# Products without use on TensorE in the waits of a four-layer mixed attention kernel

## The edit

A helper issues `n` bf16 products of the identity by the identity repeated four times (128 rows, 512 columns), without a semaphore, into a PSUM bank that nobody reads before it is overwritten. It is called at the places below: in each norm (3, 1 and 7 products), ahead of the load, after the product of each addition (4, or 8 with a gate), ahead of and after the picking of heads, after every chunk of an attention's lead (1, in the cross attention 2, in the top attention 3), at the ends of attentions, and in the expert stages. Nothing else is changed.

```diff
+    def idle_products(pe, n, bank):
+        for _ in range(n):
+            pe.matmul(ps[:, bank, :], ident16[:, :], ident16[:, :].unsqueeze(1).to_broadcast([P, 4, P]), start=True, stop=True)
...
@@ Norm.tensor
                 pe.matmul(self.mean[b], mean_w[:, :], x[:, self.cols[b]], start=True, stop=True) \
                     .then_inc(self.mean_ready, 1)
+            idle_products(pe, 3, 7)
             for b in range(PAIR):
                 pe.wait_ge(self.squared, b + 1)
...
                 mm.then_inc(self.var_ready, 1)
+            idle_products(pe, 1, 7)
             for b in range(PAIR):
                 pe.wait_ge(self.inverted, b + 1)
...
                 mm.then_inc(self.spread, 1)
+            idle_products(pe, 7, 7)
@@ load_pair
+                idle_products(pe, 12, 7)
                 pe.wait_ge(loaded, 16)
@@ add_to_x
                 mm.then_inc(product_ready, 1)
+                idle_products(pe, 4 if gate is None else 8, 7)
                 if norm:
                     pe.wait_ge(added, 1)
@@ feed_forward
                 if norm:
+                    idle_products(pe, 4, 7)
                     pe.wait_ge(added, 1)
@@ project_heads
+                if rope or not tokens_only:
+                    idle_products(pe, 12, pick_banks[0])
                 for i in range(len(picks)):
+                    if i == HEADS and not rope:
+                        idle_products(pe, 5, 0)
                     pick(i)
+                idle_products(pe, 4, 2 if rope and tokens_only else 1)
@@ attention
                 for c in range(lead):
                     phase_a(c)
+                    idle_products(pe, 2 if cross else 1, 6)
...
                 mm.then_inc(all_turned, 1)
+                idle_products(pe, 4, 1)
@@ top_attention
                 for c in range(lead):
                     phase_a(c)
+                    idle_products(pe, 3, 6)
...
                 mm.then_inc(all_turned, 1)
+                idle_products(pe, 8, 1)
@@ route_and_expand
                     mm.then_inc(product_ready, 1)
+                idle_products(pe, 10, 7)
@@ mix_experts
+                idle_products(pe, 6, 7)
                 pe.wait_ge(mixed, 2)
                 pe.matmul(ps[:, 4, :], w("0out"), tmp_a[:, :], start=True, stop=True).then_inc(out_ready, 1)
+                idle_products(pe, 6, 7)
                 pe.wait_ge(added, 1)
```

## What the kernel has to compute

```python
x = L0(x, cond, ctx)   # layer norm, attention over ctx as 1601 prototypes, 3 routed experts, gate
x = L1(x, ctx, cond)   # self attention, cross attention to ctx, gelu feed-forward (16 heads of 8)
x = L2(x, cond, ctx)   # the same with rotary positions
x = L3(x, cond, ctx)   # window attention (64 wide), cross attention over the 16 best keys, swiglu

xn = ada_ln(x, t_emb, ...)
x = x + mha(xn, xn, xn, ...)          # scores / sqrt(8), softmax, weighted values, output product
x = x + mha(x, u, u, ...)             # 256 queries against 1601 context keys
xn = ada_ln(x, t_emb, ...)
x = x + gelu(xn @ ffn_w1 + b1) @ ffn_w2 + b2
```

## Baseline

| | |
|---|---|
| time, median of 3 runs | 2396.84 us (2396.52 to 2397.12) |
| profiled execution | 2405.59 us, span 2403.6 us |
| mean granted TensorE clock | 0.865 |
| TensorE matmuls busy | 2033.8 us (85%), 14750 instructions |
| VectorE busy | 1576.3 us (66%) |
| ScalarE busy | 1309.9 us (54%) |
| GpSimd busy | 137.1 us (6%) |

### Its profile

The page is one execution under the profiler, slowest core; times in us unless marked ns, Lnnn a source line. Parts: engine busy times, 40 slices in busy tenths (PEclk is TensorE's granted clock), DMA queues, the critical chain, the costliest instruction groups (busy, mean ns, idle before and its releaser), DMA issues. The chain is left out here.

```text
span 2403.6 us, 40177 instructions
## 1 busy us (share of the span) xinstructions
PE 2033.8 (85%) x14750; PEld 939.8 (39%) x14750; DVE 1576.3 (66%) x4767; ACT 1309.9 (54%) x2668; POOL 137.1 (6%) x131
## 2 busy tenths in 40 slices
PE   7987999787998867889778879987889988688887
PEld 5533344443444422333344424443434434233333
DVE  5255875466772569999533658845577715799995
ACT  1334477442775535888413436763537655268784
POOL 1003000031000100000000120000300002000000
PEclk9878899896998767999879879997979988679888
DMA  3001220002210020110010031100022000101100
GB/s 155 1 1 29 51 48 2 28 17 47 39 26 1 7 42 6 27 32 17 2 38 0 1 60 33 35 2 28 17 47 48 17 1 18 31 17 22 27 17 6
DMA packets 14333, 62.68 MB, mean 26 GB/s; under 512 B 5665, under 2 KB 5793, under 8 KB 11041
## 3 DMA queue, kind: packets, MB, share of 16 engines
q1 hardware_dynamic: 14112, 59.86, 11.8%
HBM read 14.47 MB, written 0.52 MB: 6 GB/s over the span
## 5 line engine op out<-in xcount | busy, mean ns | idle before, releaser
L1001 DVE TENSOR_REDUCE maxima<-ps 128x1 f32<-128x801 f32 (+3 forms) x656 | 583.3, 920 | 145.7 <-PE ps L854 98.8
L1133 ACT ACTIVATE shared<-ps 128x512 f32<-128x512 f32 (+1 forms) x960 | 521.3, 597 | 214.9 <-PE ps L901 212.9
L1359 DVE MAX8 ctx<-ps 128x8 f32<-128x100 f32 (+1 forms) x2048 | 379.6, 250 | 27.2 <-PE ps L1254 26.5
L1487 ACT ACTIVATE shared<-ps 128x512 f32<-128x512 f32 (+1 forms) x416 | 247.3, 601 | 67.4 <-PE ps L1290 50.3
L920 PE MATMUL ps<-shared,values 128*32 128x256 f32 (+1 forms) x3328 | 269.4, 396 | 0.0
L1254 PE MATMUL ps<-k_room,q_stack 96*128 96x400 bf16 (+1 forms) x512 | 181.9, 381 | 80.3 <-DVE ctx L1359 78.2
L901 PE MATMUL ps<-q_stack,k_room 99*128 99x256 bf16 (+1 forms) x1504 | 241.6, 284 | 1.9 <-ACT shared L1133 1.3
L854 PE MATMUL ps<-k_room,q_stack 96*128 96x512 bf16 (+2 forms) x768 | 214.1, 372 | 21.9 <-DVE maxima L1001 13.4
L1474 ACT ACTIVATE shared<-ps 128x512 bf16<-128x512 f32 (+1 forms) x344 | 206.0, 599 | 35.2 <-PE ps L1281 34.8
L901 PEld LDWEIGHTS ps<-q_stack,k_room 99*128 99x128 bf16 (+1 forms) x1504 | 115.1, 101 | 181.2 <-ACT shared L1133 110.7
L1281 PE MATMUL ps<-q_stack,k_room 99*128 99x256 bf16 (+1 forms) x832 | 172.2, 293 | 7.3 <-DVE shared L1436 6.9
(11 more groups left out here) (253 smaller groups left out, 2694.5 us busy)
## 6 DMA issues: line engine op xcount, KB each, us to landing
k_room<-k_room SPq DMA_DIRECT2D x80, 300.2 KB
k_room<-k_parts SPq DMA_DIRECT2D x120, 100.1 KB
weights<-in_weights SPq DMA_DIRECT2D x1, 5187.0 KB, 17.4
shared<-shared SPq DMA_DIRECT2D x16, 300.2 KB
ctx<-in_ctx SPq DMA_DIRECT2D x2, 1601.0 KB, 6.9
shared<-in_rope SPq DMA_DIRECT2D x2, 1601.0 KB, 6.6
q_stack<-neg_rows SPq DMA_DIRECT2D x192, 3.0 KB
shared<-k_parts SPq DMA_DIRECT2D x24, 100.1 KB
```

The source lines that it names most:

```text
L1001: dve.tensor_reduce(dst, src, AX.X, ALU.max).then_inc(max_done, 1)
L1133: e = act.activation(probs[n % 4][0:rows, 2 * hp:2 * hp + 2, :], src, ACT.Exp, scale=SCALE)
L1359: m = dve.max(candidates[:, u % 2, r, at:at + 8], ps[:, n % 3, k:QUARTERS[quarter][1]:pieces])
L1487: act.activation(probs[n % 4][0:rows, 2 * hp:2 * hp + 2, :], src, ACT.Exp, scale=SCALE) \
```

## Timing with the edit

Change in run time: -1.8%.

The kernel takes 2356.99 us (2350.97 to 2357.46, four executions) where the kernel before takes 2396.98 us. The ratio is 0.982, with a 95% interval of 0.980 to 0.984: 40 us faster, clear of noise. A second series of the same kernel gave 2354.73 us against 2403.22 us, 0.979 (0.977 to 0.981).

A forecast was written before the change was run, and what follows sets the result against it. Bound by a changing engine, with TensorE's clock falling between stages; 41 us gain a pair, less a quarter 31, less 4 cost, net 27 to 30, about 60 in all: 2337 us, range 2288 to 2382.

The forecast's parts named there:

- The slower outcome: Clock doesn't rise, products take 0.5 us each; 84 lead chunks lose 0.8 us, 18 norms 2 us: 2497 us, chance 0.09.
- the quarter taken off for stretches without products: Taken off 41 us a pair, leaving 31, for stretches where the clock still falls: unit ends inside attentions, steady top attention.
- Norms and additions: Some 9 norms and additions a pair gain 1 to 2 us each, 14 us a pair.
- Nine wide projections and feed-forward stretches: Nine such stretches a pair, no longer starting at a low clock, gain about 1.7 us each, 15 us a pair.
- The starts behind four long leads: TensorE's work following four long leads a pair gains about 3 us each, 12 us a pair.
- the cross lead lost nothing at 0.50: A cross attention's lead runs at clock 0.50 but is VectorE's (2.00 of 2.00 us busy), so nothing is lost there.
- The cost of products that outlast their wait: Some 20 places overrun the wait by a few tenths, and first products meet a low clock: 4 us a pair.

## Review

### Why the prediction was right, and which of its terms were not

**The main cause.** The kernel is 40 us faster (0.982) because TensorE's clock no longer falls in the chains of small dependent pieces, above all in the norms: 12 norms went from 100.1 to 82.8 us and the 6 that stand ahead of a feed-forward, four of them measured with it, from 77.4 to 63.0, 31.7 us together. The same 1060 products with 16 columns in place of 512, at the same places, gave 1.002 and a mean granted clock of 0.863, as before the change: the gain hangs on the work that fills the waits and the clock that goes with it, not on instructions or their order. The Trainium skill says of this, in "TensorE: Matmul & The Clock Gate", under "What's actually happening": "the default state is throttled, and activity releases the throttle". The trace agrees: 0.50 in most of a cross attention's lead before, where TensorE waited between chunks, and 1.00 in the same lead with products in these waits.

**The direction and the range held.** The forecast was 2337 us in 2288 to 2382; 2356.99 was measured, two thirds of the forecast gain of 60 us. The slower outcome, with a clock that would not rise and products that outlast VectorE in the leads, did not come: the cross lead runs at 1.00 and its chunks are not later but earlier (two chunks in 1.80 us, 1.93 before). The sum itself gives 27 us a pair (31 of gain less 4 of cost), 54 in all; the forecast went by 30 and 60. Two of its terms, taken up below, were together 17 to 20 us a pair too high, and the quarter taken off for stretches without products, 10 us, made up half of that: that the sum came so near is in part luck.

**Norms and additions, priced at 14 us a pair: right.** Norms and the feed-forwards behind four of them gave 15.9 us a pair, of which about 3.4 are the feed-forwards' own (the first layer of one went from 5.35 to 3.67 us, two a pair); a norm that ran wholly at 0.50 went from 9.46 to 7.48 us. The additions gave 1.7 us a pair in one profiled execution, 0.9 of it the first product of the projection behind one of them. In another they gave nothing in sum, since the last addition of the first pair, with the store and the loop's turn in it, took 11.8 us (9.3 before), and those behind the top attention 4.0 and 4.1 (3.0 before).

**Nine wide projections and feed-forward stretches, at 1.7 us each, 15 a pair: this is the term that was wrong.** It measured 3.4 to 4.4: the 3.4 of the feed-forwards in layers 1 and 2, nothing in that of layer 3 (8.59 and 8.53 us), and 0 to 1 us a pair in the twelve head projections (216.3 to 214.3 us, 216.2 in another execution), though TensorE's products in them became faster. Layer 3's two projections gained 1.0 us each (22.1 to 21.1 and 9.6 to 8.6). In layer 2's token projection, 28.6 and 30.6 us before and 30.1 after, the products themselves stand ahead of the picks of heads. In the query projections of layers 1 and 2 a gain turned into a longer wait: GpSimd clears a buffer from the stage's start on, VectorE now reaches its first conversion to bf16 earlier, and that conversion ends when GpSimd does. Timeline of layer 1, in the kernel before:

```profile
228.40 2.76 POOL L600 MEMSET shared<- 96x3202 f32 x1 [6.31 <-POOLq L439]
...
231.21 2.76 POOL L601 MEMSET shared<- 32x3202 f32 x1
...
232.54 1.72 DVE L706 CAST scratch<-shared 128x512 bf16<-128x512 f32 x1
```

And after:

```profile
215.15 2.76 POOL L612 MEMSET shared<- 96x3202 f32 x1 [5.54 <-POOLq L449]
...
217.62 0.69 DVE L721 TENSOR_TENSOR shared<-shared,scratch 128x512 f32<-128x512 f32 x1 [2.80 <-ACT scratch L692]
217.97 2.76 POOL L613 MEMSET shared<- 32x3202 f32 x1
218.35 2.67 DVE L723 CAST scratch<-shared 128x512 bf16<-128x512 f32 x1
```

The cast takes 2.67 us, where it took 1.72 before and takes 0.43 where GpSimd is quiet; it ends at 221.02 us, 0.3 us after the memset, and so it did before. From the first memset's start to the cast's end it is 5.87 us, and was 5.86: nothing is left of the earlier start. In layer 2 the cast went from 0.42 to 1.84 us, and that stretch is 5.72 us, 5.73 before. So these stages, measured from VectorE's first instruction, took 11.0 to 11.9 us and 13.0 us after, where they had taken 11.0 and 12.7 to 12.9; the 11.9 stands where the clock fell once more in the picks behind the cast (5.94 us for 48 products, 5.04 in the other pair). The Trainium skill, in "SBUF — State Buffer" under "Who interferes with whom", says that VectorE in its two-port modes, which casts can enter, and GpSimd share a pair of ports, which the one that issues first holds for its whole instruction while the other waits; the trace agrees with it, and a tensor-by-tensor subtraction beside the same memsets kept its 0.69 us.

**The starts behind four long leads, at about 3 us each, 12 a pair: half of it or less.** Self attentions gave 4.0 us a pair, cross attentions 2.3 to 4.5, and the top attention cost 2.7: 3.6 to 5.8 in sum. It was right that the top attention's lead is VectorE's (4.00 of 4.00 us busy with and without the products); it was wrong to count a gain behind it. Without its 143 products a pair the stage took 302.3 and 300.3 us where the change has 304.9 and 304.0, and the kernel 2349.0 us (its interval overlaps the change's). That the cross lead lost nothing at 0.50 was slightly wrong too: VectorE was busy all the time in both, but its 21 chunks took 21.1 us before and 20.0 after.

**The cost of products that outlast their wait, 4 us a pair: right in kind, low in size.** A norm that had a clock of 1.00 before went from 5.76 to 6.2 us, because its last seven products end 0.4 us after VectorE is done; a norm with its feed-forward took 11.8 us at full clock in the kernel with products in projections and attentions alone, and 12.2 with products of its own. With nine norms a pair that alone is an estimated 4 us. The top attention's products cost the 2.7 us named above, and behind it, in the first pair, the start of the next norm is 1.45 us late because eight products met a low clock and took 3.62 us. A first pick of heads came 4.13 us late in layer 2 (12 products in 4.20 us); leaving these twelve out gave no faster kernel (2354.2 against 2354.7 us), so that delay isn't all on the path.

**The split.** With the products in the short stages alone the kernel took 2374.5 us, with those in projections and attentions alone 2391.1, where before stood at 2400.4 in the same series: 26 and 9 us, together somewhat less than the 40 of the change. What isn't settled is why stages move without an edit in them: between two executions of the same changed kernel the cross attentions differ by 4.3 us in sum and the prototype and expert stages by 4.4. The clock falls once more or less there, and no run here was made to pin when.

### What to carry to other kernels

A product without use pays where a chain of short dependent pieces on TensorE sets the end and the clock is down; price it by the stage (here 2 us for a whole norm at half clock, and 0.4 us lost for one at full clock), and check that it is TensorE whose pace the stage follows. Where VectorE fills the stage, or another wait ends last, the clock comes up and the time doesn't move, so mean clock is no measure: 0.892 went with 2374 us, 0.927 with 2391, and 0.938 with 2349. Size the filler for the clock that it will meet: eight products that fit a wait at full clock took 3.62 us at half and made the next stage late.

### What the runs showed of the hardware that was not expected

1060 products of 16 columns kept TensorE busy for 88.2 us in all, 1060 of 512 columns for 299.7 us, 3.4 times as long for 32 times the columns; yet the first left the mean clock at 0.863 and the second brought it to 0.957. A VectorE conversion from f32 to bf16 beside a GpSimd memset took 2.67 us where it takes 0.43 alone, and a subtraction beside the same memsets took its usual 0.69 us. And a stage that another engine fills can be slower at a higher clock: the top attentions took 608.9 us with their lead at 1.00 and 602.6 with it at 0.50, the products being in the way of the real ones at its edges.
